# First block of a two-layer conditioned transformer: side products of the adaLN tables moved, layer 1's tables spread over the stages, last division in front of the modulation

## The chip, the cores and the metric

One core of a Trainium2 chip runs the kernel. The metric is device time in microseconds (us) of one execution. The kernel before took 882.59 us (median of 3 runs, 882.17 to 884.65). Engines: TensorE (PE in the rows, PEld for its weight loads), VectorE (DVE), ScalarE (ACT), GpSimd (POOL) and SyncE (SP), whose queue issues all transfers.

## The reference

The input x is 64 sequences of 64 tokens with 256 features. Two transformer layers follow one another. Each has an attention half (16 heads of 16 features) and an MLP half (256 to 1024 to 256, exact gelu), and each half begins with a layer norm that a per-sequence condition scales and shifts (adaLN):

```
mod = silu(cond) @ Wada + bada                      # layer 0: six parts
sh_a, sc_a, gt_a, sh_m, sc_m, gt_m = split(mod, 6)
x = x + gt_a * attention(norm(x, g1, be1) * (1 + sc_a) + sh_a)   # causal
x = x + gt_m * mlp(norm(x, g2, be2) * (1 + sc_m) + sh_m)

sc1, sh1 = split(cond @ w_adaln1.T + b_adaln1, 2)   # layer 1, and sc2, sh2
x = x + attention(norm(x) * (1 + sc1) + sh1)        # padding mask
x = x + mlp(norm(x) * (1 + sc2) + sh2)
```

So there are 64 rows of conditions, and from them come tables of 64 columns (scale, shift) for each feature of each half of each layer, and two gates for layer 0.

## The kernel before, in words

Work goes in blocks of 8 sequences (512 tokens): 8 blocks for layer 0, then 8 for layer 1. Step n does the attention half of block n together with the MLP half of block n-1, so that TensorE finds MLP products to do while the softmax passes through the other engines. In step 0 there is no MLP half: TensorE has only the attention and the side products that are described here. Each engine's list is written out by hand, a function `step` per engine, and runs in that order; semaphores carry all dependences.

The attention half of a block on TensorE: projections to queries and keys (four groups of six products 128x512, split in a high and a low part for accuracy, L351) and values; then, in groups of two sequences, scores (L403, L408) into two banks `bank_s`; transposes of the probs (L421) into `bank_t`; probs x values (`pv`, L437) into `bank_o`; transposes of the divided result (L442); projection (L448) into `bank_o[0]`. VectorE subtracts the row maximum (`shift`, L724 and L727) and divides (`divide`, L733 and L737), ScalarE takes the exponential (L926), copies the transposed probs (`read_probsT`, L931) and the transposed result (`read_attnT`, L937). `add_projection` on VectorE multiplies the projection by the gate (L743, reading `bank_o[0]`) and adds the residual (L750). The next `pv` of an even sequence writes `bank_o[0]`, so it waits for that reading:

```
if s >= 2: wait(pe, *proj_read(n, s // 2))      # in pv, s even
```

`modulate_a` (L644, L650) makes the modulated input of the next block from transposes (L337), and ScalarE converts it (`modulated_hi`, L967) for the projections. On ScalarE's list of a step the end is: `read_probsT` of sequences 6 and 7, `modulated_hi` of the next block, `read_attnT` of 6 and 7.

The side products of step 0, in the kernel before:

- At the start TensorE multiplies the condition into the attention half's tables (`mods`, L499, bank_l[0]) and does ten filler products (`keep_busy`, L491) until the modulated input of block 0 is there.
- After the values of block 0 come `mods_m0_and_gates`: the MLP half's table products (16 instructions, L499) and the gates' (8 instructions, L508), which need the second part of `wada`.
- After the first scores comes `mods_l1_and_fold`: 32 table products of layer 1 (L499, bank_l[1]) and the fold of the value bias into layer 1's output bias (4 instructions, L517).
- On VectorE `table_m0_and_gates` (L784 to L799) stands behind the values, and `tables_l1_and_fold` (L807, L808, L813) behind the first two shifts. The gates go through DRAM by SyncE's queue (L276, L245) and come back spread over the tokens.

Of the kernel before, what the change touches and what calls it, by code (L numbers as in the profile page):

```python
# [29 lines left out]
P = 128  # L30
NSEQ, S, D = 64, 64, 256
H, HD = 16, 16
MLP = 1024
BS = 8
# [3 lines left out]
KT = D // P  # L38
# [43 lines left out]
def build(nc, a, out):  # L82
    with ExitStack() as ctx:
# [237 lines left out]
        def _(pe):  # L321
# [166 lines left out]
            def keep_busy(bank, operand, count):  # L488

                for _ in range(count):  # L490
                    pe.matmul(bank[:, 0:P], operand, operand, start=True, stop=True)  # L491

            def mods(bank, weights, vec):

                for i, w in enumerate(weights):
                    for j in range(KT):
                        for k in range(KT):
                            o0 = (i * KT + j) * NSEQ
                            mm = pe.matmul(bank[:, o0:o0 + NSEQ], w[:, k, j * P:(j + 1) * P], vec[:, k, :], start=(k == 0), stop=(k == KT - 1))  # L499
                mm.then_inc(mods_done, 1)  # L500
# [7 lines left out]
                        mm = pe.matmul(bank_o[0][0:NSEQ, g * D:(g + 1) * D], siluT[:, k, :], wada[:, k, at * D:(at + 1) * D], start=(k == 0), stop=(k == KT - 1))  # L508
                mm.then_inc(gates_done, 1)

            def mods_l1_and_fold():
                pe.wait_ge(wad1_loaded, 32)
                mods(bank_l[1], [w[:, :, h * D:(h + 1) * D] for w in (wad1, wad2) for h in range(2)], condT)
                first_use(wproj_loaded[1])
                pe.wait_ge(tables_ready, 2)
                for k in range(KT):
                    mm = pe.matmul(bank_l[0][:, 0:D], bv_wide[:, k, :], wproj[1][:, k, :], start=(k == 0), stop=(k == KT - 1))  # L517
                mm.then_inc(fold_done, 1)
# [6 lines left out]
            mods(bank_l[0], [wada[:, :, at * D:(at + 1) * D] for at in (1, 0)], siluT)  # L525
            pe.wait_ge(ident_loaded, 16)
            transposes_a(0)
            keep_busy(bank_l[1], cond, 10)

            def step(st):  # L530
                if st.mlp and st.mlp[0] == 0:
                    pe.wait_ge(tables_ready, 4)
                if st.attn:
                    n, l, b = st.attn
                    qkv(n, l, st.mlp)
                    if n == 0:
                        mods_m0_and_gates()
                        pe.wait_ge(zeroed, 3)
                if st.mlp:
                    m, lm, bm = st.mlp  # L540
                if not st.attn:
                    keep_busy(bank_t[0], ident[:, :], 10)
                    transposes_m(m)
                    keep_busy(bank_t[0], ident[:, :], 8)
                    up_first_two(m, lm)
                    for c in range(2, MC):
                        up(m, lm, c)
                    for t in range(NT):
                        down(m, lm, t, alone=True)
                    return  # L550
                scores(n, l, b, 0)
                if n == 0:
                    mods_l1_and_fold()
                if st.mlp:
                    up_first_two(m, lm)
                    for c in range(2, MC // 2):
                        up(m, lm, c)
                for g in range(1, BS // 2):
                    if g == 1:
                        scores(n, l, b, 1)  # L560
                        if st.mlp:
                            up(m, lm, 4)
                    for s in (2 * g - 2, 2 * g - 1):
                        probs_transposes(n, s)
                    if st.mlp and g == 1:
                        up(m, lm, 5)
                    elif st.mlp:
                        down(m, lm, 0 if g == 2 else 2, 0, MC if g == 2 else 4)
                    for s in (2 * g - 2, 2 * g - 1):
                        pv(n, s)  # L570
                    if g < 3:
                        scores(n, l, b, g + 1)
                    if st.mlp and g == 1:
                        up(m, lm, 6)
                    elif st.mlp and g == 2:
                        down(m, lm, 1, 0, 4)
                    elif st.mlp:
                        down(m, lm, 2, 4, 6)
                    for s in (2 * g - 2, 2 * g - 1):
                        attn_transpose(n, s)  # L580
                    if st.mlp and g == 1:
                        up(m, lm, 7)
                    elif st.mlp and g == 2:
                        down(m, lm, 1, 4, MC)
                    elif st.mlp:
                        down(m, lm, 2, 6, MC)
                    project(n, l, g - 1)
                for s in (6, 7):
                    probs_transposes(n, s)
                if st.nxt:  # L590
                    transposes_a(st.nxt[0], after_step=n)
                if st.mlp:
                    down(m, lm, 3, 0, 4)
                for s in (6, 7):
                    pv(n, s)
                if st.mlp:
                    down(m, lm, 3, 4, 6)
                for s in (6, 7):
                    attn_transpose(n, s)
                if st.mlp:  # L600
                    down(m, lm, 3, 6, MC)
                project(n, l, 3)
# [8 lines left out]
        def _(dve):  # L611
# [177 lines left out]
                    i = dve.scalar_tensor_tensor(out=mod_add[:, 0, norm, k, :], in0=sh_ps, scalar=col(sh, k), in1=table_tmp[:, k, :], op0=ALU.add, op1=ALU.add)  # L789
                i.then_inc(tables_ready, 1)  # L790

            def table_m0_and_gates():
                dve.wait_ge(mods_done, 2)
                dve.wait_ge(tables_ready, 1)
                table_l0(1, "g2", "be2", "bada_sh_m")
                dve.wait_ge(gates_done, 1)
                dve.wait_ge(bada_loaded, 16)
                for g in range(2):
                    dve.tensor_tensor(gates[:, g, :], bank_o[0][0:NSEQ, g * D:(g + 1) * D], bada_gates[:, g, :], ALU.add).then_inc(gates_ready, 1)  # L799

            def tables_l1_and_fold():
                dve.wait_ge(mods_done, 3)
                for norm, sh in enumerate(("sh1_1", "sh2_1")):
                    for k in range(KT):
                        sc_ps = bank_l[1][:, (2 * norm * KT + k) * NSEQ:(2 * norm * KT + k + 1) * NSEQ]
                        sh_ps = bank_l[1][:, ((2 * norm + 1) * KT + k) * NSEQ:((2 * norm + 1) * KT + k + 1) * NSEQ]
                        dve.tensor_scalar(mod_mul[:, 1, norm, k, :], sc_ps, col1[:, 4 + 2 * norm + k:5 + 2 * norm + k], None, ALU.add)  # L807
                        i = dve.tensor_scalar(mod_add[:, 1, norm, k, :], sh_ps, col(sh, k), None, ALU.add)  # L808
                i.then_inc(tables_ready, 1)

                dve.wait_ge(fold_done, 1)
                dve.wait_ge(rows_loaded, 16)
                dve.tensor_tensor(row("bproj_1"), bank_l[0][:, 0:D], row("bproj_1"), ALU.add).then_inc(tables_ready, 1)  # L813
# [4 lines left out]
            dve.wait_ge(tables_ready, 1)  # L818
            modulate_a(0, 0, 0, soon=True)
            rest(0, hi_done_a, lo_done_a)  # L820
            stats_a(1)
            wait(dve, xnT_done_a, KT)
            normalise_a(1)
            dve.wait_ge(zeroed, 3)

            def step(st):
# [18 lines left out]
                for t in range(NT):  # L845
                    if st.mlp and t == 2:
                        rest(m, hi_done_m, lo_done_m)
                    values(n, t)
                if n == 0:
                    table_m0_and_gates()  # L850
                shift(n, 0)
                shift(n, 1)
                if n == 0:
                    tables_l1_and_fold()

                def meanwhile(g):

                    if g == 1 and st.nxt and n > 0:
                        for t in range(NT - 1):
                            tile_stats_a(n + 1, t)  # L860
                    if g == 3 and st.nxt and n > 0:
                        normalise_a(n + 1, m if st.mlp else -1)
                    if g == 4 and st.nxt:
                        rest(n + 1, hi_done_a, lo_done_a)
                    if g == 4:
                        variances_m(n, 0)
# [13 lines left out]
                shift(n, 2)  # L880
                shift(n, 3)
                for g in range(1, BS // 2 + 1):
                    if g == BS // 2 and st.nxt:
                        modulate_a(*st.nxt, m)
                    divide(n, 2 * g - 2)
                    divide(n, 2 * g - 1)
                    if g < BS // 2 - 1:
                        shift(n, 2 * g + 2)
                    if g < BS // 2 - 1:
                        shift(n, 2 * g + 3)  # L890
                    if st.mlp and g > 1:
                        add_down(m, lm, bm, g - 2)
                    meanwhile(g)
                    add_projection(n, l, b, g - 1)
                    tile_stats_m(n, g - 1)
                    afterwards(g)
# [327 lines left out]
```

## Time and profile before

| what | value |
|---|---|
| median of 3 runs | 882.59 us (882.17 to 884.65) |
| the profiled execution | 882.15 us |
| its span, first to last instruction | 880.4 us |
| TensorE busy | 851.1 us (97%) |
| VectorE busy | 615.1 us (70%) |
| ScalarE busy | 551.8 us (63%) |
| GpSimd busy | 373.8 us (42%) |
| granted TensorE clock, mean | 0.994 |

Busy is the time in which an engine executes an instruction; a busy TensorE is not one at its peak, since its products are pipelined. Rows of the trace give a start (us from the span's start), a duration (us, for several instructions merged from the first to the last), the engine, the line of the kernel, the operation, what it writes and reads, how many instructions the row stands for, and in brackets how long the engine was idle before and what ended that.

### The profile page before, as it was taken

How to read it: one execution, taken by the hardware profiler on the slowest of the kernel's cores; microseconds unless marked ns; L12 is line 12 of the kernel's file. 1: busy time of each engine (PE TensorE's matmuls, PEld its weight loads, DVE VectorE, ACT ScalarE, POOL GpSimd, SP SyncE). 2: the span in 40 equal slices, each digit the busy share in tenths (PEclk: the TensorE clock that was granted, in tenths of full speed). 3: DMA queues.
4: the chain of work that ended last, by engine and by line, in shares of the span. 5: the costliest groups of instructions: out<-in, count | busy, mean ns of one | idle time of the engine just before them, and what ended most of it. 6: DMA issues, size and time to landing. Idle time of an engine off the chain costs nothing.

```text
span 880.4 us, 19921 instructions
## 1 busy us (share of the span) xinstructions
PE 851.1 (97%) x7572; PEld 738.3 (84%) x7572; DVE 615.1 (70%) x1606; ACT 551.8 (63%) x1025; POOL 373.8 (42%) x404
## 2 busy tenths in 40 slices
PE   7989999999999999999999999999999999999988
PEld 6767988979898897978878788897988879798877
DVE  6866786868778687776958668577675857767550
ACT  4538467493856749376593856848476584847733
POOL 4605537182452817348073451615235061433424
PEclk9989999999999999999999999999999999999999
DMA  9410040300303021031200301010010101000000
GB/s 312 107 36 14 2 133 1 94 4 1 97 2 97 2 61 37 2 96 40 85 1 1 99 2 51 2 52 2 1 52 2 52 1 27 26 1 25 1 25 25
DMA packets 32974, 36.86 MB, mean 42 GB/s; under 512 B 2224, under 2 KB 30640, under 8 KB 32880
## 3 DMA queue, kind: packets, MB, share of 16 engines
q1 hardware_dynamic: 32880, 35.60, 13.9%
q8 instruction: 60, 0.98, 0.5%
q14 instruction: 34, 0.28, 0.1%
HBM read 27.08 MB, written 8.52 MB: 40 GB/s over the span
## 4 chain that ended last, share of the span: by engine, by line
PE 79%; ACT 13%; issue 5%; DVE 3%; DMA 0%; POOL 0%; POOLq 0%; SPq 0%; DVEq 0%; ACTq 0%
PE bank_l L483 20%; PE bank_l L351 11%; PE bank_t L351 8%; PE bank_o L448 6%; PE bank_o L437 6%; PE bank_s L351 5%; PE bank_t L421 5%; ACT probs L926 4%; ACT hid_full L947 4%; PE bank_s L408 3%; PE bank_l L465 3%; PE bank_o L351 3%; ACT L947 2%; PE bank_o L442 2%; PE bank_l L337 2%
## 5 line engine op out<-in xcount | busy, mean ns | idle before, releaser
L1110 POOL TENSOR_TENSOR hid_lo<-hid_full,hid_hi 128x512 fp32r<-128x512 f32 x128 | 162.9, 1299 | 55.5 <-ACT hid_hi L959 55.1
L483 PE MATMUL bank_l<-w_hi,hid_hi 128*128 128x256 f32 x480 | 146.5, 305 | 0.0
L483 PE MATMUL bank_l<-w_hi,hid_lo 128*128 128x256 f32 x480 | 134.0, 279 | 0.0
L483 PE MATMUL bank_l<-w_lo,hid_hi 128*128 128x256 f32 x480 | 133.8, 279 | 0.0
L724 DVE TENSOR_REDUCE row_max<-bank_s 128x8 f32<-128x512 f32 x128 | 87.8, 686 | 52.9 <-PE bank_s L408 52.4
L931 ACT ACTIVATE probsT<-bank_t 128x512 f32<-128x512 f32 x128 | 69.1, 591 | 67.0 <-PE bank_t L421 67.0
L1073 POOL TENSOR_TENSOR rstd_m<-ve_m,half_neg 128x3 f32<-128x3 f32 (+1 forms) x32 | 23.3, 727 | 182.4 <-DVE ve_m L627 182.4
L483 PEld LDWEIGHTS bank_l<-w_hi,hid_hi 128*128 128x128 f32 x480 | 91.0, 189 | 3.1
L351 PE MATMUL bank_l<-xm_hi,w_hi 128*128 128x512 f32 x192 | 83.1, 433 | 9.1 <-ACT hid_full L947 9.1
L727 DVE TENSOR_TENSOR probs<-bank_s,row_max 128x512 f32<-128x512 f32 x128 | 88.5, 691 | 4.4
L483 PEld LDWEIGHTS bank_l<-w_lo,hid_hi 128*128 128x128 f32 x480 | 90.5, 188 | 0.0
L947 ACT ACTIVATE hid_full<-bank_l,cols 128x512 f32<-128x512 f32 x128 | 84.7, 686 | 9.1 <-PE bank_l L470 2.2
L483 PEld LDWEIGHTS bank_l<-w_hi,hid_lo 128*128 128x128 f32 x480 | 90.1, 188 | 0.0
L937 ACT ACTIVATE attnT<-bank_o 128x128 f32<-128x128 f32 x128 | 30.1, 275 | 92.6 <-PE bank_o L442 92.2
L733 DVE RECIPROCAL recip<-bank_o 128x8 f32<-128x8 f32 x128 | 26.2, 205 | 88.3 <-PE bank_o L437 88.3
L437 PEld LDWEIGHTS bank_o<-vals,probsT 128*64 128x64 f32 x2048 | 64.9, 138 | 16.9 <-issue 5.8
L959 ACT ACTIVATE hid_hi<-hid_full 128x512 fp32r<-128x512 f32 x128 | 77.3, 630 | 1.2
L926 ACT ACTIVATE probs<-probs 128x512 f32<-128x512 f32 x128 | 73.8, 626 | 4.9 <-DVE probs L727 4.6
L437 PE MATMUL bank_o<-vals,probsT 128*64 128x34 f32 x2048 | 72.1, 225 | 4.5 <-ACT probsT L931 4.5
L351 PE MATMUL bank_l<-xm_hi,w_lo 128*128 128x512 f32 x192 | 76.0, 396 | 0.0
L408 PEld LDWEIGHTS bank_s<-kpar,qsel 64*128 64x128 f32 x1024 | 67.8, 189 | 1.6
L448 PE MATMUL bank_o<-wproj,attnT 128*128 128x256 f32 x256 | 67.0, 384 | 1.7 <-ACT attnT L937 1.7
(146 smaller groups left out, 1997.3 us busy)
## 6 DMA issues: line engine op xcount, KB each, us to landing
x_in<-in_x SPq DMA_DIRECT2D x8, 512.0 KB, 6.5
gate_a<-gate_table SPq DMA_DIRECT2D x16, 256.0 KB, 4.3
gate_m<-gate_table SPq DMA_DIRECT2D x16, 256.0 KB, 5.1
between_layers<-x_attn SPq DMA_DIRECT2D x8, 512.0 KB, 5.8
x_in<-between_layers SPq DMA_DIRECT2D x8, 512.0 KB, 4.9
out<-x_attn SPq DMA_DIRECT2D x7, 512.0 KB, 3.3
stage<-in_w SPq DMA_DIRECT2D x2, 1024.0 KB, 10.7
early<-in_wada SPq DMA_DIRECT2D x1, 1024.0 KB, 8.1
```

The costliest lines, as they stand in the source:

```text
L351: mm = pe.matmul(out_, lhs(k, w, x), rhs(k, w, x), start=(i == 0), stop=(i == len(passes) - 1))
L408: mm = pe.matmul(bank_s[u][:, at:at + P].rearrange("p (e k) -> p e k", e=2), qsel[r, j, s, :, :].rearrange("p a q -> p (a q)"), kpar[r, j, ...
L437: mm = pe.matmul(bank_o[s % 2][a * S:(a + 1) * S, pp * VW:(pp + 1) * VW], probsT[:, pp % 2, (s % 2 * KT + pp // 2) * P + a * S:(s % 2 * KT ...
L448: mm = pe.matmul(bank_o[0][:, 0:D], attnT[:, k, t * P:(t + 1) * P], wproj[l][:, k, :], start=(k == 0), stop=(k == KT - 1))
L483: mm = pe.matmul(bank[:, 0:D], hid[x][:, c, t * P:(t + 1) * P], w2[w][:, c, :], start=(c == x == w == 0), stop=(c == MC - 1 and x == 1))
L724: dve.tensor_reduce(row_max[:, x % 2, :], src, AX.X, ALU.max).then_inc(max_done, 1)
L727: dve.tensor_tensor(at, src, row_max[:, x % 2, :].unsqueeze(2).to_broadcast([P, H // 2, S]), ALU.subtract).then_inc(shifted, 1)
L926: act.activation(probs[:, s % 4, :], probs[:, s % 4, :], ACT.Exp, scale=SCALE).then_inc(probs_ready, 1)
L931: act.activation(probsT[:, s % 2, :], bank_t[s % 2][:, :], ACT.Copy).then_inc(probsT_ready, 1)
L947: act.activation(hid_full[:, c % 4, :], bank_l[c % 2][:, :], ACT.Gelu, bias=col(f"b1_{l}", c)).then_inc(gelu_done, 1)
L959: act.activation(hid[0][:, c, :], hid_full[:, c % 4, :], ACT.Copy).then_inc(hid_hi_done, 1)
L1110: pool.tensor_tensor(hid[1][:, c, :], hid_full[:, c % 4, :], hid[0][:, c, :].bitcast(F32), ALU.subtract).then_inc(hid_lo_done, 1)
```

## The change

All of it is in the first block.

- TensorE: the filler products ahead of block 0's queries go from ten to four, and `mods_m0_and_gates` moves from behind the values to behind them, in front of the queries.
- TensorE: layer 1's products are split in halves. The first stays behind the first scores, the second goes between the probs transposes and `pv` of the first group, the fold to the same place of the second group.
- VectorE: the gate additions (`gate_table`) move in front of block 1's statistics, the MLP half's table behind block 1's normalisation. Layer 1's tables and the fold's addition move from behind the first two shifts to the second group, between its last shift and `add_projection`.
- VectorE: in step 0 the last two divisions stand before `modulate_a` of block 1, not after it.

The lists of ScalarE, GpSimd and SyncE are not edited.

```diff
@@ tensor
+            def mods_l1(i, w):
                 pe.wait_ge(wad1_loaded, 32)
-                mods(bank_l[1], [w[:, :, h * D:(h + 1) * D] for w in (wad1, wad2) for h in range(2)], condT)
+                for h in range(2):
+                    for j in range(KT):
+                        for k in range(KT):
+                            o0 = ((2 * i + h) * KT + j) * NSEQ
+                            mm = pe.matmul(bank_l[1][:, o0:o0 + NSEQ], w[:, k, h * D + j * P:h * D + (j + 1) * P], condT[:, k, :], start=(k == 0), stop=(k == KT - 1))
+                mm.then_inc(mods_done, 1)
+
+            def fold():
                 first_use(wproj_loaded[1])
...
             transposes_a(0)
-            keep_busy(bank_l[1], cond, 10)
+            keep_busy(bank_l[1], cond, 4)
+            mods_m0_and_gates()
...
                     qkv(n, l, st.mlp)
                     if n == 0:
-                        mods_m0_and_gates()
                         pe.wait_ge(zeroed, 3)
...
                 scores(n, l, b, 0)
                 if n == 0:
-                    mods_l1_and_fold()
+                    mods_l1(0, wad1)
...
                     for s in (2 * g - 2, 2 * g - 1):
                         probs_transposes(n, s)
+                    if n == 0 and g == 1:
+                        mods_l1(1, wad2)
+                    if n == 0 and g == 2:
+                        fold()
@@ vector
-            def table_m0_and_gates():
-                dve.wait_ge(mods_done, 2)
-                dve.wait_ge(tables_ready, 1)
-                table_l0(1, "g2", "be2", "bada_sh_m")
+            def gate_table():
                 dve.wait_ge(gates_done, 1)
                 dve.wait_ge(bada_loaded, 16)
...
             def tables_l1_and_fold():
-                dve.wait_ge(mods_done, 3)
+                dve.wait_ge(mods_done, 4)
...
             rest(0, hi_done_a, lo_done_a)
+            gate_table()
             stats_a(1)
             wait(dve, xnT_done_a, KT)
             normalise_a(1)
+            dve.wait_ge(mods_done, 2)
+            table_l0(1, "g2", "be2", "bada_sh_m")
...
-                if n == 0:
-                    table_m0_and_gates()
                 shift(n, 0)
                 shift(n, 1)
-                if n == 0:
-                    tables_l1_and_fold()
 
                 def meanwhile(g):
 
+                    if n == 0 and g == 2:
+                        tables_l1_and_fold()
...
-                    if g == BS // 2 and st.nxt:
+                    if g == BS // 2 and st.nxt and n > 0:
                         modulate_a(*st.nxt, m)
                     divide(n, 2 * g - 2)
                     divide(n, 2 * g - 1)
+                    if g == BS // 2 and n == 0:
+                        modulate_a(*st.nxt, m)
```

## Rows read from the trace of the kernel before

**Rows 1.** The page's chain that ended last, shares of the span by engine
```profile
PE 79%; ACT 13%; issue 5%; DVE 3%; DMA 0%; POOL 0%; POOLq 0%; SPq 0%; DVEq 0%; ACTq 0%
```

**Rows 2.** The chain in order of time: start us, us, what
```profile
15.87 2.86 PE bank_t L351 x10
...
24.35 1.73 PE bank_l L499 x16
...
29.17 3.71 PE bank_l L499 x32
32.88 0.92 PE bank_l L517 x4
...
60.30 4.47 PE bank_t L351 x12
...
113.95 2.80 PE bank_t L351 x12
```

**Rows 3.** Timeline of VectorE, first block
```profile
16.46 1.40 DVE L616 BATCH_NORM_STATS2 stats_a<-x_in 128x6 f32<-128x256 f32 x4
...
22.05 1.41 DVE L701 TENSOR_SCALAR kpar<-bank_s,cols 128x512 f32<-128x512 f32 x2 [1.27 <-PE bank_s L351]
...
26.12 0.34 DVE L784 TENSOR_SCALAR mod_mul<-bank_l,col,cols 128x64 f32<-128x64 f32 x1
...
27.99 0.75 DVE L799 TENSOR_TENSOR gated_m<-bank_o,gated_a 64x256 f32<-64x256 f32 x2 [0.38 <-PE bank_o L508]
29.20 0.69 DVE L724 TENSOR_REDUCE row_max<-bank_s 128x8 f32<-128x512 f32 x1 [0.46 <-PE bank_s L408]
...
47.84 0.41 DVE L743 TENSOR_TENSOR gated_a<-bank_o,gate_a 128x256 f32<-128x256 f32 x1
...
53.95 1.29 DVE L644 TENSOR_TENSOR tmp_mod<-bank_s,mod_mul 128x512 f32<-128x512 f32 x2 [0.29 <-PE bank_s L337]
...
56.36 0.20 DVE L733 RECIPROCAL recip<-bank_o 128x8 f32<-128x8 f32 x1
```

**Rows 4.** Timeline of TensorE, first block
```profile
11.21 3.08 PE L491 MATMUL bank_l<-condT 128*128 128x128 f32 x20
...
36.87 1.13 PE L437 MATMUL bank_o<-vals,probsT 128*64 128x34 f32 x32 [0.83 <-ACT probsT L931]
...
48.69 1.13 PE L437 MATMUL bank_o<-vals,probsT 128*64 128x34 f32 x32 [0.74 <-ACT probsT L931]
...
53.95 1.13 PE L437 MATMUL bank_o<-vals,probsT 128*64 128x34 f32 x32
56.94 0.91 PE L442 MATMUL bank_o<-ident,attn_n 128*128 128x128 f32 x2 [1.86 <-DVE attn_n L737]
58.22 2.07 PE L448 MATMUL bank_o<-wproj,attnT 128*128 128x256 f32 x4 [0.37 <-ACT attnT L937]
```

**Rows 5.** Timeline of ScalarE, first block
```profile
45.45 0.45 ACT L937 ACTIVATE attnT<-bank_o 128x128 f32<-128x128 f32 x2 [1.66 <-PE bank_o L442]
...
55.88 1.23 ACT L967 ACTIVATE xm_hi<-tmp_mod 128x512 fp32r<-128x512 f32 x2 [2.04 <-DVE tmp_mod L650]
```

**Rows 6.** Transfers: two issues on SyncE's queue, then KB and us from issue to landing
```profile
4.22 0.43 SPq L262 DMA_DIRECT2D early<-in_wada  x1
...
7.41 0.57 SPq L267 DMA_DIRECT2D gated_a<-in_bada_gates  x1
...
early<-in_wada SPq DMA_DIRECT2D x1, 1024.0 KB, 8.1
...
gated_a<-in_bada_gates SPq DMA_DIRECT2D x1, 128.0 KB, 9.2
```

**Rows 7.** Stretches: length, busy (x count) of PE, PEld, DVE, ACT, POOL; clock; DMA share; GB/s
```profile
32.90:34.90 2.00, 2.00 (x22) 1.51 (x21) 1.96 (x9) 1.60 (x2) 1.21 (x1) 1.00 0.99 246
34.90:47.95 13.05, 10.53 (x139) 8.69 (x136) 11.24 (x24) 5.64 (x13) 9.31 (x10) 1.00 0.22 43
...
57.01:63.82 6.81, 6.44 (x15) 4.74 (x16) 4.82 (x18) 1.57 (x5) 1.53 (x2) 0.50 0.13 39
```

More of the change, by code:

```diff
@@ L509, in mods_m0_and_gates @@
                 mm.then_inc(gates_done, 1)
-            def mods_l1_and_fold():
+            def mods_l1(i, w):
                 pe.wait_ge(wad1_loaded, 32)
-                mods(bank_l[1], [w[:, :, h * D:(h + 1) * D] for w in (wad1, wad2) for h in range(2)], condT)
+                for h in range(2):
[5 more added lines that the diff above has]
+            def fold():
                 first_use(wproj_loaded[1])
```

## The prediction

> **What bounds the kernel now.** I read the page's chain of waits first: TensorE (PE) carries 79% of it and nothing else comes near [rows 1]. The change, however, touches only the first block, which ends where block 1's projections start, by 60.3 us [rows 2], and there the picture is another. The chain in order of time shows, within 60 us of a span of 880.4 us, side products of TensorE in line with the attention: the MLP half's and the gates' (from 24.35 us), layer 1's (3.71 us), the bias fold (0.92 us) [rows 2]. So I went through that block engine by engine, looking at the idle time ahead of each instruction: VectorE (DVE) [rows 3], TensorE [rows 4], ScalarE (ACT) [rows 5], the transfers [rows 6], and the granted clock [rows 7]. From block 1 on nothing is edited, so what the block's end gains or loses is what the span gains or loses. The profiled execution took 882.15 us against a span of 880.4; the sum is made against that. The median of the three runs shown is 882.59, so 0.44 above it. About 0.3%, 2.65 us, can be told from no change.
>
> **Part 1, products ahead of the queries.** TensorE's 20 filler instructions ran 3.08 us from 11.21 [rows 4]; 8 of them stay, so 8 x 0.154 = 1.2 us, to 12.4. The late half of wada has landed by then (issued 4.22, landing 8.1 later: 12.3) [rows 6]. The products of the MLP half and the gates took from 24.35 [rows 2] to 27.99, where VectorE's gate addition had waited for them [rows 3]: 3.64 us. In the new place they end at 12.4 + 3.64 = 16.1. The queries ran freely from 15.87 with ten of their twelve products left [rows 2]; now all twelve start at 16.1, at 2.80 / 12 = 0.23 us each [rows 2], so keys and values come 0.23 + 2 x 0.23 = 0.7 us later and the 3.64 us behind them are gone. TensorE alone would reach the first scores 2.9 us earlier.
>
> VectorE does not follow so far. The gate additions (0.75 us) now stand ahead of block 1's statistics, which started at 16.46 [rows 3], and wait for the later of the products (16.1) and the gate bias (issued 7.41, landing 9.2 later: 16.6) [rows 6]. They end at 17.35: +0.9. The MLP table, which ran from 26.12 to 0.38 us before 27.99, so 1.49 us, now precedes the keys; the 1.27 us for which the keys waited on TensorE [rows 3] cover that much of both. The keys start at 22.05 - 1.27 + 0.9 + 1.49 = 23.2 (their products are there at 22.7). Keys and values take 26.12 - 22.05 = 4.1 us, so the first subtraction of a maximum starts at 27.2 instead of 29.20: **2.0 us early**. Behind the waiting gate addition on VectorE's list stand those statistics, whose reader, the transposes of block 1, comes only just before the modulation at 53.95: no cost there. The gate table's store and loads on SyncE's queue only move earlier, behind the same loads as before: nothing.
>
> **Part 2, layer 1's products split.** Today TensorE runs all 32 (3.71 us) and the fold (0.92, to 33.8) before the second scores [rows 2]. Now one half, 1.86 us, stands there, and ends at about 25.05 (24.35 + 0.7) + 1.2 (the first scores, 27.99 to 29.20 [rows 3]) + 1.86 = 28.1. The second scores need the first two shifts, four instructions of 0.69 us like the one at 29.20 [rows 3], so from 27.2 to 29.95. TensorE so idles 1.9 us, **gap A**, and starts the second scores at 30.0 instead of 33.8. Before the first probs x values it now has the other half of the products; today that place has a wait of 0.83 us for ScalarE [rows 4]. From second scores to first probs x values were 36.87 - 33.8 = 3.07 us; now 3.07 - 0.83 + 1.86 = 4.1, at 34.1. **Gain 2.7 us.** The fold (0.92) goes into the next such wait, in the second group; I take it to be as long as the third group's 0.74 [rows 4]: +0.2, so 2.5 left.
>
> **Part 3, layer 1's tables on VectorE.** Nine instructions, 1.96 us busy [rows 7], move from behind the first two shifts, where they were covered by the fold and the scores, to the second group, between the last shift and the gating of projection 1, which ended at 47.84 + 0.41 = 48.25 [rows 3]. The next probs x values, at 48.69 [rows 4], write the bank that this gating reads, so they wait for it. It had 0.44 us to spare; 1.96 - 0.44 = **1.5 us lost**, and TensorE idles 0.74 + 1.5 = 2.25 us, **gap B**. Behind it ScalarE, too, has nothing to do. 1.0 us of the gain is left.
>
> **Part 4, the last division first.** Today the modulation for block 1 runs 53.95 to 56.36 and the divisions after it [rows 3]. Probs x values of the last two sequences end at 55.08 (53.95 + 1.13) [rows 4]; a division takes under 0.58 us (begun at 56.36 [rows 3], read by TensorE at 56.94 [rows 4]), so I put the end of the last at 55.6, and the modulation starts 1.65 us later. TensorE's last transposes start at some 55.1 rather than 56.94. But on ScalarE's list, which is not edited, the conversions of the modulated input stand ahead of the two reads of these transposes. They ended at 55.88 + 1.23 = 57.1 [rows 5]; now at 58.75, then the reads (0.45 for two in a row [rows 5]) to 59.2. The last projection starts at 59.2 instead of 58.22 [rows 4]: **+1.0 us**, and that uses up the rest. The gap in front of it grows to some 3.5 us.
>
> **Clock.** Today TensorE does nothing from 55.08 to 56.94 [rows 4], and from 57.01 to 63.82 the granted clock is 0.50, that is 1.2 GHz; with waits up to 0.83 us [rows 4] it stayed at 1.00 from 34.90 to 47.95 [rows 7]. In that slow stretch twelve products took 4.47 us against 2.80 at the full clock [rows 2], and the projection 2.07 [rows 4] against 0.92 for the fold, which is four products of the same size [rows 2], so it cost 1.67 + 1.15 = 2.8 us. That price stays with part 4's gap. What gaps A and B do to the clock no row shows. The bounds for each are 0 and 2.8. B, at 2.25 us, is clearly longer than the 1.86 after which the clock fell, has more short waits behind it (0.37 us and the like) and no long run of products; I take 2.0, nearer the upper end, as some waits on VectorE and ScalarE hide a part. A, at 1.9, is the length of that gap, but with products on both sides; I take 0 and make the other end a rival. The Trainium skill ("TensorE: Matmul & The Clock Gate", section "Why this matters for your kernels") asks to avoid idle gaps between bursts of matmuls longer than both A and B to keep the clock; by it both would cost nothing and the sum would be +0.0. Today's gap of 1.86 us speaks against it: it is shorter too, and the clock fell.
>
> **Sum:** -2.7 + 0.2 + 1.5 + 1.0 = 0.0 us, plus 2.0 for the clock behind B: 882.15 + 2.0 = 884.2 us, with some 0.1 us for the division behind the delayed gating: **884.3 us**. That is 0.2% over the median: no change that can be told.
>
> **Rivals.**
> 1. *Slower: the clock falls at gap A as well*, at the second scores (L408) behind the second shift. For: it is as long as the gap that did it. Against: products on both sides. Price 2.0 to 2.8, as at B: 886.3 to 887.1 us. It decides as soon as the clock reads 0.50 between 28 and 36 us. Chance 0.32.
> 2. *The clock falls at neither gap.* 882.2 us, the sum without the clock. For: the waits up to 0.83 us did nothing to the clock. Against: the gap from 55.08 to 56.94. Chance 0.18. The rule of the Trainium skill named above would have it so.
> 3. *Faster: no gap costs clock, part 4's neither.* The slow stretch ended 5.6 us after the projection had started (58.22 to 63.82), so its end is not tied to the start of work; if the clock is up when block 1's projections run, today's 2.8 us come back on top of rival 2: 879.4 us. Against: that gap doubles. Chance 0.10.
>
> **How the numbers follow.** The forecast has 0.40. Slower by over 0.3% (above 885.2): most of rival 1 and a fifth of the forecast, 0.35. Faster by over 0.3% (below 879.9): most of rival 3 with a little for errors of part 1, 0.10. The rest, 0.55, is no change. The range goes from 880.0, which leaves out most of rival 3, to 887.2, just past the upper end of rival 1.
>
> **What would show it.** In the changed profile: the first shift near 27.2 us, second scores near 30 and first probs x values near 34 show parts 1 and 2; gating of projection 1 about 2 us behind the last shift, with TensorE idle until it, part 3; ScalarE reading the last two transposes only after both conversions, and the last projection near 59 us plus what the clock took, part 4. A clock of 0.50 from some 48 us on shows B's price; at 30 to 36 us, rival 1. The prediction is wrong if block 1's projections start over 2.6 us earlier than now, if VectorE's tables find room without delaying probs x values, or if a cost appears behind block 1.

## The result and the profile after

The changed kernel took 886.07 us (median of 7 runs, 885.07 to 886.32) against 882.34 for the kernel before in the same session: ratio 1.0037, 95% interval 1.0022 to 1.0051, so slower by 3.7 us. The interval leaves out no change, but its lower end lies under the forecast's bound of 0.3%. The forecast was 884.3 in a range from 880.0 to 887.2. Its profiled execution has a span of 884.1 us against 880.4.

All of it lies in the first block: block 1's first query product starts at 63.77 us, before at 59.73, 4.0 us later. TensorE's timeline of the changed kernel (its lines L337 to L483 are those of before, VectorE's and ScalarE's are numbered 8 to 11 higher):

```profile
30.08 0.61 PE L403 MATMUL bank_s<-causal,both_halves 64*128 64x512 bf16 x2 [1.58 <-DVE probs L738]
...
35.56 1.13 PE L437 MATMUL bank_o<-vals,probsT 128*64 128x34 f32 x32
...
41.55 1.13 PE L437 MATMUL bank_o<-vals,probsT 128*64 128x34 f32 x32
...
49.01 1.13 PE L437 MATMUL bank_o<-vals,probsT 128*64 128x34 f32 x32 [2.32 <-DVE gated_a L754]
...
57.02 1.21 PE L437 MATMUL bank_o<-vals,probsT 128*64 128x34 f32 x32
...
62.26 2.07 PE L448 MATMUL bank_o<-wproj,attnT 128*128 128x256 f32 x4 [3.06 <-ACT attnT L948]
63.77 0.99 PE L351 MATMUL bank_t<-xm_hi,wqkv_hi 128*128 128x512 f32 x1
```

The second, fourth, fifth and sixth of these answer to [rows 4], the third and the last to these two of the kernel before:

```profile
42.81 1.13 PE L437 MATMUL bank_o<-vals,probsT 128*64 128x34 f32 x32 [0.74 <-ACT probsT L931]
...
59.73 0.99 PE L351 MATMUL bank_t<-xm_hi,wqkv_hi 128*128 128x512 f32 x1
```

Where there was a wait of 0.74 us for ScalarE's copy there is now one of 2.32 for VectorE's gating, and the last projection waits 3.06 us for ScalarE's reads. VectorE's timeline (first fence, against [rows 3]) shows why the first, ScalarE's (second, against [rows 5]) why the second:

```profile
27.28 0.69 DVE L735 TENSOR_REDUCE row_max<-bank_s 128x8 f32<-128x512 f32 x1
...
46.58 0.28 DVE L815 TENSOR_SCALAR mod_mul<-bank_l,col 128x64 f32<-128x64 f32 x1
...
48.45 0.42 DVE L754 TENSOR_TENSOR gated_a<-bank_o,gate_a 128x256 f32<-128x256 f32 x1
...
58.73 1.28 DVE L655 TENSOR_TENSOR tmp_mod<-bank_s,mod_mul 128x512 f32<-128x512 f32 x2
```

```profile
60.65 1.23 ACT L978 ACTIVATE xm_hi<-tmp_mod 128x512 fp32r<-128x512 f32 x2 [4.63 <-DVE tmp_mod L661]
61.78 0.42 ACT L948 ACTIVATE attnT<-bank_o 128x128 f32<-128x128 f32 x2
```

The tables run from 46.58 to the gating at 48.45; the conversions stand ahead of the reads, which then run in one go. Four stretches of the changed kernel (length, busy and count of PE, PEld, DVE, ACT, POOL, then the granted clock, DMA share, GB/s):

```profile
26.00:34.00 8.00, 6.42 (x57) 5.85 (x54) 5.37 (x11) 5.98 (x10) 6.45 (x3) 0.79 0.60 134
34.00:46.00 12.00, 11.06 (x143) 9.48 (x143) 9.03 (x21) 4.72 (x12) 8.72 (x10) 1.00 0.01 1
46.00:58.00 12.00, 9.09 (x91) 7.42 (x91) 6.03 (x21) 3.87 (x8) 0.00 (x0) 0.72 0.01 2
58.00:68.00 10.00, 6.63 (x25) 4.94 (x23) 7.76 (x25) 2.63 (x6) 1.53 (x2) 0.66 0.13 35
```

The clock is below 1.00 in three of them; between 26 and 68 us the kernel before had it down only once, from 57.01 to 63.82 [rows 7]. (Both profiles also have it at 0.50 from about 9.5 to 12.5 us.) The 4.0 us, step by step, each the distance between two of TensorE's rows before and after:

| from, to | before | after | change |
|---|---|---|---|
| start to first probs x values | 36.87 | 35.56 | -1.3 |
| to those of sequence 2 (fold) | 5.94 | 5.99 | +0.05 |
| to those of sequence 4 (tables) | 5.88 | 7.46 | +1.6 |
| to those of sequence 6 (slow clock) | 5.26 | 8.01 | +2.75 |
| to the last projection (order of division) | 4.27 | 5.24 | +1.0 |
| to block 1's first query product | 1.51 | 1.51 | 0.0 |

### The profile page after: what moved, and what is told of

Same layout as the page of the kernel before. It is cut to its first block, busy times and chain, and to the rows that moved or that the text cites. A ratio compares the mean times of both kernels' runs of the same rounds, so it can differ in the third digit from the quotient of the medians.

```text
span 884.1 us, 19896 instructions
## 1 busy us (share of the span) xinstructions
PE 853.1 (96%) x7560; PEld 740.7 (84%) x7560; DVE 615.6 (70%) x1606; ACT 551.8 (62%) x1025; POOL 373.2 (42%) x404
## 4 chain that ended last, share of the span: by engine, by line
PE 77%; ACT 14%; issue 5%; DVE 3%; DMA 0%; POOL 0%; POOLq 0%; SPq 0%; ACTq 0%; DVEq 0%
PE bank_l L483 20%; PE bank_l L351 11%; PE bank_t L351 8%; PE bank_o L448 6%; PE bank_o L437 6%; PE bank_s L351 5%; PE bank_t L421 5%; ACT probs L937 4%; ACT hid_full L958 4%; PE bank_s L408 3%; PE bank_o L351 3%; PE bank_l L465 2%; ACT L958 2%; PE bank_o L442 2%; PE bank_s L337 2%
## 5 line engine op out<-in xcount | busy, mean ns | idle before, releaser
L483 PE MATMUL bank_l<-w_hi,hid_hi 128*128 128x256 f32 x480 | 146.4, 305 | 0.0
L483 PE MATMUL bank_l<-w_hi,hid_lo 128*128 128x256 f32 x480 | 134.0, 279 | 0.0
L483 PE MATMUL bank_l<-w_lo,hid_hi 128*128 128x256 f32 x480 | 133.7, 279 | 0.0
L483 PEld LDWEIGHTS bank_l<-w_hi,hid_hi 128*128 128x128 f32 x480 | 91.0, 189 | 3.1
L483 PEld LDWEIGHTS bank_l<-w_lo,hid_hi 128*128 128x128 f32 x480 | 90.5, 188 | 0.0
L483 PEld LDWEIGHTS bank_l<-w_hi,hid_lo 128*128 128x128 f32 x480 | 90.1, 188 | 0.0
L948 ACT ACTIVATE attnT<-bank_o 128x128 f32<-128x128 f32 x128 | 29.9, 275 | 95.1 <-PE bank_o L442 94.7
```

The lines of the kernel that those rows point to most:

```text
L483: mm = pe.matmul(bank[:, 0:D], hid[x][:, c, t * P:(t + 1) * P], w2[w][:, c, :], start=(c == x == w == 0), stop=(c == MC - 1 and x == 1))
```

## The experiments

Each ran beside the kernel before (882.2 to 882.7 in its three sessions). The first three leave the waits and fill them with dummy products (fillers), which are meant to change nothing but the clock.

**Filler in the second gap, ahead of probs x values of sequence 4.**

```diff
+                    if n == 0 and g == 3:
+                        keep_busy(bank_o[1], cond, 14)
                     for s in (2 * g - 2, 2 * g - 1):
                         pv(n, s)
```

> The changed kernel with 28 filler instructions on TensorE (14 products, some 2.2 us at 0.08 us each) in the gap before probs x values of sequences 4 and 5, which waits for the gating of projection 1. The wait itself stays. Theory (the clock falls because of this gap, and the slow stretch behind it costs as much again as the wait): the granted clock stays 1.00 from 34 us to the gap before the last projection; probs x values of 4 still start near 49.0, but those of 6 follow 5.3 us later as before the change (8.0 in the changed kernel), so some 2.7 us come back: 883.4 us against 886.07. Rival (what stretches the work there is the late tables on VectorE, not the clock): the 8.0 us stay whatever the clock does, 886 us.

Measured: 885.49 us (ratio to the kernel before 1.0039, 1.0025 to 1.0052). TensorE's timeline of this run:

```profile
48.14 3.29 PE L491 MATMUL bank_o<-condT 128*128 128x128 f32 x28
51.36 1.13 PE L437 MATMUL bank_o<-vals,probsT 128*64 128x34 f32 x32
...
56.63 1.13 PE L437 MATMUL bank_o<-vals,probsT 128*64 128x34 f32 x32
```

The fillers took 0.12 us each, not 0.08, and so ran about 1 us past the wait they should fill: the time tells nothing. The distance does: 51.36 to 56.63 is 5.27 us, against 5.26 in the kernel before, with VectorE's tables where the change put them. The 2.75 us were the clock.

**Filler in the first gap, ahead of the second scores.**

```diff
                     mods_l1(0, wad1)
+                    keep_busy(bank_l[0], cond, 13)
```

> The changed kernel with 26 filler instructions (13 products, some 2.1 us) behind the first half of layer 1's products, in the gap before the second scores. Theory (the clock falls because of this gap): the clock reads 1.00 from 13 us to the second gap, the second scores start as in the changed kernel (30.1) and the first probs x values 4.1 us later, at 34.2 rather than 35.56: 1.4 us less at that point, 884.7 us if it is kept to the end. Rival (the slow stretch is hidden behind VectorE's shifts and the copies of the probs): first probs x values stay near 35.5 and the time near 886.

Measured: 886.7 us (1.0046, 1.0034 to 1.0058). Again too long: the second scores came at 32.85, the first probs x values 3.98 us later against 5.48 in the changed kernel's profile (4.1 expected).

```profile
32.85 0.39 PE L403 MATMUL bank_s<-causal,both_halves 64*128 64x512 bf16 x2
...
36.83 1.13 PE L437 MATMUL bank_o<-vals,probsT 128*64 128x34 f32 x32
```

It is not the filler that shortens this distance. In the three profiles that leave the gap unfilled and keep the clock up there (division undone, reads first, and the combination without filler, all below) it is 3.97 us; in the other two where the clock fell (second gap filled, tables later) it is 5.57. So a slow clock there costs 1.5 to 1.6 us in an execution where it occurs; here the overlong filler took that back.

**Both gaps, fillers of the right length.** 8 and 9 products instead of 13 and 14.

> The changed kernel with shorter fillers in both gaps: 16 instructions before the second scores and 18 before probs x values of 4, at the 0.12 us each that the first two filler runs showed (1.9 and 2.1 us), so that no wait grows. Theory (the clock takes 1.4 us behind the first gap and 2.7 behind the second): clock 1.00 from 16 us to the gap before the last projection; 5.4 us... less 1.3 for what the phase of the clock hides in some runs: 882.0 to 883.3 us against 886.07. Rival (what the fillers save is lost again, since VectorE sets both waits): 885.5 or more, as with either of the long fillers.

Measured: 883.64 us (1.0006, 0.9997 to 1.0015), 2.4 under the changed kernel. The first two of these rows are stretches of this run as above, the others its TensorE:

```profile
26.00:34.00 8.00, 8.00 (x86) 7.61 (x82) 6.19 (x13) 6.84 (x11) 6.26 (x3) 1.00 0.63 143
46.00:58.00 12.00, 7.94 (x103) 6.47 (x101) 8.71 (x27) 4.25 (x11) 0.00 (x0) 1.00 0.00 1
```

```profile
47.87 1.13 PE L437 MATMUL bank_o<-vals,probsT 128*64 128x34 f32 x32 [0.31 <-DVE gated_a L757]
53.13 1.13 PE L437 MATMUL bank_o<-vals,probsT 128*64 128x34 f32 x32
...
59.80 0.99 PE L351 MATMUL bank_t<-xm_hi,wqkv_hi 128*128 128x512 f32 x1
```

All of the change's waits are still there, and without the slow clock block 1 begins at 59.80, where it began before the change (59.73). That is the forecast's sum without the clock, +0.0. The median gained a little less than expected, and the rival is out. The 1.3 us that the expectation takes off for the phase of the clock are shown by no run.

**Layer 1's tables one group later on VectorE.**

```diff
-                    if n == 0 and g == 2:
+                    if n == 0 and g == 3:
                         tables_l1_and_fold()
```

> The changed kernel with layer 1's tables and the fold's addition on VectorE one group later: behind the divisions of sequences 4 and 5, where VectorE waits for the projection anyway, instead of ahead of the gating of projection 1. Theory (the tables ahead of the gating make the wait of 2.3 us, and this the slow clock): probs x values of 4 start 1.6 us earlier, at 47.4, the clock stays 1.00 up to the last gap, and 1.6 + 2.7 = 4.3 us come back: 881.8 us, about the kernel before. Rival 1 (VectorE's two microseconds delay something in the next group instead): less than 2 us come back. Rival 2 (the clock falls anyway, from the first gap on): 1.6 us come back, 884.5.

Measured: 883.45 us (1.0008, 0.9999 to 1.0017): 2.6 us back, not 4.3. In the profile probs x values of 4 start at 47.86 after a wait of 0.74 us for ScalarE, as before the change, and the clock is 1.00 from 34.8 to 58 us; block 1 begins at 59.73.

```profile
47.86 1.13 PE L437 MATMUL bank_o<-vals,probsT 128*64 128x34 f32 x32 [0.74 <-ACT probsT L942]
```

The mechanism is shown: the wait is gone and with it the slow clock behind it. The clock behind the first gap did fall in this profile (0.50 from 31.2 to 34.5 us), but it was up again before the second; the second rival, with 1.6 us, is out. The runs spread from 882.17 to 885.47, and the profiled one, 882.62, is one of the fastest; what the others lost was not looked at.

**The division again behind the modulation.** The change's last part undone.

> The changed kernel with the last two divisions again behind the modulation of block 1. Theory (dividing first only moves the modulation, and with it ScalarE's conversions, which stand ahead of the reads of the last transposes): from probs x values of 6 to the last projection 4.3 us, as in the kernel before, instead of 5.2; 1.0 us comes back, 885.1 us. Rival (dividing first helps, since TensorE's last transposes come earlier): the last projection starts no earlier and the time is 886 or more.

Measured: 885.05 us (1.0022, 1.0010 to 1.0034).

```profile
56.63 1.13 PE L437 MATMUL bank_o<-vals,probsT 128*64 128x34 f32 x32
...
60.90 2.07 PE L448 MATMUL bank_o<-wproj,attnT 128*128 128x256 f32 x4 [0.37 <-ACT attnT L946]
```

From probs x values of 6 to the last projection it is 4.27 us, as before the change: 1.0 us back, as expected. The times spread from 881.40 to 886.69, so it is the distance that shows it and not the median alone.

**ScalarE's reads ahead of its conversions,** added to the change, in step 0:

```diff
+                if n == 0:
+                    read_attnT(n, 6)
+                    read_attnT(n, 7)
                 if st.nxt:
                     modulated_hi(st.nxt[0], mod_add_a, hi_done_a)
-                read_attnT(n, 6)
-                read_attnT(n, 7)
+                if n > 0:
+                    read_attnT(n, 6)
+                    read_attnT(n, 7)
```

> The changed kernel with ScalarE's two reads of the last transposes ahead of its two conversions of block 1's modulated input, in step 0 alone. Theory (dividing first fails only because these reads stand behind the conversions): the last projection starts some 3 us earlier, while VectorE still modulates; from probs x values of 6 to block 1's first query product 4.4 us (first conversion) instead of 6.75: 2.4 us less, 883.7 us. Rival (the slow clock, not the order, sets the end): the projection moves but block 1's products start as late or run slow for longer, under 1 us comes back.

Measured: 883.42 us (1.0005, 0.9996 to 1.0014), 2.65 under the changed kernel. The profiled execution, 881.70, is the shortest of the eleven. TensorE's timeline of this run:

```profile
55.92 1.35 PE L437 MATMUL bank_o<-vals,probsT 128*64 128x34 f32 x32
...
58.61 1.13 PE L448 MATMUL bank_o<-wproj,attnT 128*128 128x256 f32 x4 [0.37 <-ACT attnT L948]
...
60.46 0.47 PE L351 MATMUL bank_t<-xm_hi,wqkv_hi 128*128 128x512 f32 x1 [0.72 <-ACT xm_hi L978]
```

The projection now runs while VectorE modulates; 4.54 us to block 1's first product instead of 6.75. And with no wait over 0.72 us the clock is 1.00 from 58 to 68 us in this run, where it was 0.66 in the changed kernel.

**The same end alone, on the kernel before** (division first and reads first, nothing else).

> The kernel before with nothing but this: in step 0 the last two divisions ahead of the modulation, as in the change, and ScalarE's two reads ahead of its conversions. Theory: from probs x values of 6 to block 1's first query product 4.4 us instead of 5.8, so 1.4 us less, 881.1 us against 882.54; where the clock then also stays at 1.00 behind it, another 1.7 us (twelve products 2.80 instead of 4.47 us), 879.4. Rival (the division was no loss in the change by itself and this order gains nothing): 882.5.

Measured: 881.27 us (0.9987, 0.9975 to 0.9998). From probs x values of 6 (56.83) to block 1's first product (61.14) 4.31 us, against 5.78 before. Behind it the clock did stay at 1.00 in the profiled execution, as hoped, but it fell earlier instead, and probs x values of 6 came 6.94 us behind those of 4, not 5.26. This execution, 883.23, is the longest of the eleven, so it does not stand for the median. Stretches of this run:

```profile
46.00:49.20 3.20, 2.73 (x22) 1.98 (x18) 2.74 (x5) 0.89 (x3) 0.00 (x0) 1.00 0.00 0
49.20:52.60 3.40, 2.04 (x35) 1.54 (x36) 2.04 (x7) 2.23 (x6) 0.00 (x0) 0.99 0.02 5
52.40:56.00 3.60, 3.60 (x14) 3.12 (x15) 1.28 (x3) 0.60 (x1) 0.00 (x0) 0.53 0.00 0
```

**Part 1 alone, on the kernel before.** Products and gate additions in front of the queries, six fillers less, the MLP table ahead of the keys; layer 1's products, tables and the last division as before.

> The kernel before with part 1 of the change alone: products of the MLP half and gates and the gate additions in front of the queries, six fillers less, the MLP table ahead of the keys. Layer 1's 32 products and the fold stay in one piece before the second scores, its tables behind the first two shifts, the last division behind the modulation. Theory (part 1 is a gain by itself, and the split of layer 1's products gained nothing, since VectorE's shifts set the second scores there while the whole run of products would end at 26.5 + 3.7 + 0.95 = 31.1): second scores at 31.1, first probs x values 3.1 us later at 34.2 instead of 36.87, without any gap of 2 us, so 2.7 us less than the kernel before: 879.9 us. Rival (the split was needed, VectorE's tables now delay the third shift and with it the copies of the probs): first probs x values not before 35.5, 881.5 us or more.

Measured: 879.67 us (0.9969, 0.9957 to 0.9982), 2.5 us under the kernel before. The second scores follow the fold without a gap and the first probs x values 3.14 us later (32.54, 35.68). Both came 1.4 us later than expected, since in this execution (881.30, the longest of the nine) the first scores already start at 26.69 us and not near 25.3; the last section says more on this. VectorE's tables delay nothing: the third shift starts 0.17 us after the second scores.

```profile
32.54 0.39 PE L403 MATMUL bank_s<-causal,both_halves 64*128 64x512 bf16 x2
...
35.68 1.13 PE L437 MATMUL bank_o<-vals,probsT 128*64 128x34 f32 x32 [0.83 <-ACT probsT L929]
```

**Combinations.** Three versions: the change with tables later, reads first and 8 filler products in the first gap; the same without filler; part 1 alone with the new end on the kernel before.

> The changed kernel with the three repairs together: layer 1's tables one group later on VectorE, ScalarE's reads ahead of its conversions in step 0, and 16 filler instructions before the second scores. Theory: the terms add: 883.45 (tables later alone) less 1.4 (clock behind the first gap) less 2.4 (reads first) = 879.6 us, 0.3% under the kernel before. Rival (what one repair gains is taken by the next wait, above all by the slow clock somewhere else): 882 us or more, no better than the kernel before.

> The changed kernel with tables later and reads first, without the 16 fillers in the first gap. Theory (the clock behind the first gap takes 1.4 us, and more where it stays down longer): 878.13 + 1.4 = 879.5 us, up to 881. Rival (the first gap costs no time once the second is gone): 878.1.

> Part 1 alone as in the run before, plus the last two divisions ahead of the modulation with ScalarE's two reads ahead of its conversions in step 0. Theory: the two add: 2.7 and 1.4 us under the kernel before, 878.5 us, as good as the combination with fillers (878.1) with none of them. Rival: the clock falls once somewhere, 880 us.

Measured: 878.13 (0.9944, 0.9931 to 0.9957), 878.28 (0.9954, 0.9941 to 0.9967) and 878.20 us (0.9952, 0.9939 to 0.9964). They cannot be told from one another and beat both kernels, the one before by some 4 us and the changed one by 8. Two things follow. The filler is worth nothing there: in the profile without it TensorE waits 1.96 us before the second scores, and yet

```profile
26.00:34.00 8.00, 6.04 (x68) 5.64 (x66) 6.34 (x13) 6.38 (x10) 6.30 (x3) 1.00 0.64 132
```

the clock stays up, as it did behind that gap in three of the six profiles that have it unfilled (in the changed kernel, in that with the second gap filled and in that with tables later it fell). My theory of 1.4 us for that gap fell with this run: it holds where the clock falls, and it does not always. And layer 1's split adds nothing: the third version leaves those 32 products in one piece, and its first probs x values start at 34.46 us, those of the other two at 34.66.

## Why the prediction was right, and where it was off

**Part 1** came as worked out: first shift at 27.28 (27.2), second scores at 30.08 (30.0); alone it is worth 2.5 us by the medians.

**Part 2**, the split, was put down as 2.7 us together with part 1, and that credit belongs to part 1 alone: run without the split it gave the same. VectorE's shifts end about when the unsplit products would: in the combinations without filler the second scores start at 30.69 us with the split and at 31.32 without it. I worked out gap A, which is just the time the moved half had filled, and did not ask what the unsplit version would do. In the changed kernel only 1.3 us arrived, as the clock was down from 29.9 to 33.4 us.

**Part 3**: 1.5 us of wait, measured 1.6. **Part 4**: +1.0, measured 1.0, and undoing it gave 1.0. The reason, ScalarE's order, is shown by the run that edits only that.

**The clock** is the term that was mis-sized. "I take 0" for gap A: in the profile of the changed kernel it cost 1.4. "I take 2.0" for gap B: 2.75 in that profile, at the upper bound of 2.8. That price is not fixed, though: in the four profiles that leave gap B unfilled, probs x values of 6 follow those of 4 after 8.01, 7.92, 8.01 and 6.89 us instead of 5.26, so it was 2.7 us three times and 1.6 once. The bound was a little high itself: it compares the slow projection's 2.07 us, a row of the timeline, with the fold's 0.92, a piece of the chain. With a projection at the full clock from a timeline (1.13 us, as in the run with the reads first) the old slow stretch cost 2.6.

The first rival, the clock falling at both gaps, is thus what the profiled execution did, but with 4.1 us for the two where it had 4.0 to 4.8; together with the rest that makes 886. So the time lay inside the range, near the upper end that this rival had set, and beyond the point from which it counts as slower, which had 0.35; no change, with 0.55, did not come. What spoke against gap A, products on both sides, did not hold in half the profiles. Whether the other six executions lost their time in the same places is not shown. They took as long with a mean clock of 0.990 to 0.992, where the profiled one had 0.988. The run with the division undone shows another way to the same point: there the first scores start 1.4 us later than in the changed kernel's profile, the clock stays up behind gap A, and the first probs x values start at 35.26 against 35.56.

The rule of the Trainium skill ("TensorE: Matmul & The Clock Gate", section "Why this matters for your kernels") asks to avoid only gaps longer than these; the clock fell after gap B in every profile that had it unfilled and stayed up in the two that filled it. Taken as a limit below which a gap costs nothing, the rule does not hold here: the measurement decides against it.

## What to carry to other kernels

Before side work is moved into a wait of one engine, look up which engine's list it stands in on the others and what is queued behind it: two microseconds of small VectorE work ahead of a reading that frees a bank cost 1.6 us directly and, in the profiled execution, 2.75 more through TensorE's clock. An instruction moved earlier on one engine helps only as far as the next engine's written order lets its result through; here two lines on ScalarE turned a loss of 1.0 us into a gain of 1.4. And try each part of a bundle alone: the first part was worth 2.5 us, the others hid it.

## What was not expected

- The clock fell without any long wait: in the kernel before with the new end alone, after waits of 0.17 to 0.83 us only, TensorE was busy 2.04 us of 3.40 before 52.6 us, and ran at 0.53 after it. In the kernel before, the same instructions, with the same 2.04 us of 3.40 (48.0 to 51.4 us), kept 1.00. The wait of 1.4 to 2.0 us before the second scores brought it down in three profiles of six.
- Filler products of the same form took 0.15 us each in the kernel before at 11 us [rows 4], where the clock was 0.50 up to about 12.8 us, and 0.12 at the full clock later, so a filler has to be priced where it will run.
- The first scores start between 25.2 and 25.6 us in the profiles of seven, and between 26.6 and 27.0 in those of four, of the eleven kernels that have the same list up to there. In all four late ones the first table products, near 7 us, take 3.65 us instead of 1.97 in the changed kernel's profile, and the eight fillers 1.91 or 1.92 us, that is 0.24 each, twice what they take at the full clock. So TensorE worked at about half the pace there, although these profiles give the granted clock as 1.00; why, was not followed up. This difference of 1.4 us is no effect of any edit, and it is in the medians too, in an unknown share of the executions.
- In eight of the thirteen profiles the clock is also down for some us between 469 and 484 us, far behind the edited block; those of the kernel before and of the changed kernel do not have it. This is a further reason to read an effect from distances inside the first block and not from the time of one execution.
